# Order of the last gathers, and where the bands end, in a two-layer sparse graph kernel

**Profile.** One profiled execution on the slowest core, in us unless ns is written; L12 is line 12 of the kernel. 1 busy time (PEld: TensorE's weight loads), 2 busy tenths in 40 slices (PEclk: granted clock), 3 DMA queues, 4 the chain that ended last, 5 costly groups with the idle time before them and its releaser, 6 DMA issues. The chain is left out here.

```text
span 1338.3 us, 20940 instructions
## 1 busy us (share of the span) xinstructions
PE 894.8 (67%) x4587; PEld 520.9 (39%) x4587; DVE 1037.0 (77%) x5369; ACT 894.6 (67%) x1288; POOL 742.1 (55%) x912
## 2 busy tenths in 40 slices
PE   3676677767666676677676776677867878582442
PEld 1233344433334344444343444334434444451342
DVE  3677777787777777889888898887899887754497
ACT  5777777878777777777777787787678765110143
POOL 1344344453534537665576665566677764667760
PEclk9588877888888888887988879988788886565566
DMA  9999999999999999999999999999999981011132
GB/s 384 404 409 403 393 394 383 386 403 409 409 390 405 380 399 394 394 378 400 406 402 348 404 399 370 402 405 397 372 403 392 397 292 36 24 35 31 47 94 72
DMA packets 111476, 443.03 MB, mean 331 GB/s; under 512 B 23604, under 2 KB 64108, under 8 KB 71348
## 3 DMA queue, kind: packets, MB, share of 16 engines
q1 hardware_dynamic: 66004, 410.46, 76.9%
q0 software_dynamic: 22816, 20.92, 5.4%
q10 hardware_dynamic: 22528, 10.25, 2.7%
HBM read 441.75 MB, written 10.24 MB: 338 GB/s over the span
## 5 line engine op out<-in xcount | busy, mean ns | idle before, releaser
L948 ACT ACTIVATE signs<-arena 128x2500 bf16<-128x2500 f32 (+1 forms) x316 | 721.5, 2283 | 103.4 <-DMA arena<-in_adj_dram 88.9
L712 PE MATMUL bank<-signs,pow 128*128 128x500 bf16 (+1 forms) x1580 | 485.5, 448 | 320.1 <-ACT signs L948 317.5
L712 PEld LDWEIGHTS bank<-signs,pow 128*128 128x128 bf16 (+1 forms) x1580 | 152.0, 110 | 535.7 <-ACT signs L948 381.0
L646 POOL DMA_INDIRECT G<-in_L_gnn_item_feat_dram,jall x237 | 237.4, 1002 | 72.2 <-issue 69.5
L642 POOL DMA_INDIRECT vraw<-in_adj_dram,vix x237 | 228.6, 965 | 73.9 <-issue 70.2
L636 POOL TENSOR_TENSOR vix<-rel,tile_base 128x3 uint32<-128x3 uint32 x79 | 15.0, 190 | 329.3 <-DVE vall L1204 292.0
L612 POOL DMA_INDIRECT Gy<-y_scratch,jpair x130 | 131.7, 1013 | 42.9 <-issue 37.5
L1017 ACT ACTIVATE sq<-agg 128x2 f32<-128x2 f32 x79 | 15.9, 201 | 154.6 <-DVE agg L1228 154.4
L612 POOL DMA_INDIRECT Gy<-y_scratch,jall x78 | 77.7, 997 | 28.8 <-issue 22.5
L740 PEld LDWEIGHTS bank<-G,M 128*128 128x128 f32 x474 | 81.8, 235 | 16.5 <-issue 7.4
L799 PE MATMUL bank<-Gy,My 64*128 64x128 f32 (+1 forms) x516 | 78.5, 333 | 14.3 <-DMA Gy<-y_scratch,jpair 8.9
(11 more groups left out here) (179 smaller groups left out, 1861.2 us busy)
## 6 DMA issues: line engine op xcount, KB each, us to landing
arena<-in_adj_dram SPq DMA_DIRECT2D x312, 1250.0 KB, 18.5
own<-in_L_gnn_item_feat_dram ACTq DMA_DIRECT2D x78, 64.0 KB
y_scratch<-arena ACTq DMA_DIRECT2D x78, 64.0 KB, 7.9
arena<-in_x_dram SPq DMA_DIRECT2D x9, 512.0 KB, 16.7
out_dram<-arena SPq DMA_DIRECT2D x18, 256.0 KB
vraw<-in_adj_dram,vix POOLq DMA_INDIRECT x237, 5.8
G<-in_L_gnn_item_feat_dram,jall POOLq DMA_INDIRECT x237, 6.2
Gy<-y_scratch,jpair POOLq DMA_INDIRECT x130, 5.7
```

The lines of the kernel that those rows point to most:

```text
L646: pool.indirect_dma_start(G[r][:, q, 0:D], None, item, bass.IndirectOffsetOnAxis(ap=jall[:, t * CH + q:t * CH + q + 1], axis=0), bounds_ch ...
L712: last = nc.tensor.matmul(psM[t % 2][:, 0:CW], pow2[0:n, blk, :], src[0:n, j * CW:(j + 1) * CW], start=(blk == 0), stop=(blk == NB - 1))
L948: nc.scalar.activation(signs[k % SIGN_RING][0:n, :], piece[k % ADJ_RING][0:n, :], ACT.Sign, accum_out=sgn_all[0:n, t, p:p + 1]).then_inc(s ...
```

**Timings so far.**

| what | value |
| --- | --- |
| median of three runs | 1345.1 us (1342.46 to 1348.7) |
| the profiled execution, its own time | 1339.89 us, span 1338.3 us |
| busy, share of the span | PE 67%, DVE 77%, ACT 67%, POOL 55% |
| mean granted TensorE clock | 0.799 of full speed |
| mean traffic over the span | HBM 338 GB/s |
| last early chunk's gather issued at | 1207.48 us |
| last y's store issued at | 1201.57 us |

**Reference program.**

```
h  = item_feat @ W_item.T + b_item
x1 = layernorm(x + relu(adj @ h + x @ W_user.T + b_user))
d  = sum(adj, axis=1) ** -0.5
out = layernorm(x1 + relu((d[:, None] * adj * d[None, :]) @ x1 @ W1))
```

**Modification.** All chunks that are left are gathered in the order of the rounds: for each group of eight tiles first its left-over bands, then its last band. Each round with left-over chunks has a semaphore of its own. The first gather waits until all y are stored (before, those of `others` waited only for the bands below the last). The first four bands end one or two tiles earlier, so the last band is two tiles wider.

```diff
-    ENDS = (29, 42, 55, 67, NT)
+    ENDS = (28, 40, 53, 65, NT)
...
-        s_G2late = sem("late_rows_gathered")
+        s_G2late = {r: sem(f"late_rows_gathered{r}") for r in range(len(rounds)) if rounds[r][1] > 0}
...
                 if c in others:
-                    into, landed_at = G2late[c], s_G2late
+                    into, landed_at = G2late[c], s_G2late[round_of[c]]
...
             pool.wait_ge(s_zlate, ZPARTS)
-            for c in others:
-                gather_y(c)
             wait_stored(NT - 1)
-            for c in final:
+            for c in range(NEARLY, len(order)):
                 gather_y(c)
...
                 if c in others:
-                    pe.wait_ge(s_G2late, 16 * len(others))
+                    pe.wait_ge(s_G2late[round_of[c]], 16 * len(rounds[round_of[c]][2]))
                     gathered = G2late[c]
```

**After the run.** New time over old: 0.9835, so faster.

The changed kernel takes 1321.43 us (median of four runs, 1320.8 to 1324.8) against 1343.78 us for the kernel before (1340.76 to 1348.7): ratio 0.9835, 95% interval 0.980 to 0.987, or 22 us less. Its profiled execution has a span of 1319.2 us.

A forecast was written before the change was run, and what follows sets the result against it. Behind the stream, VectorE's chain shifted by 31.9 us (end near 1306) and GpSimd's gathers bound the kernel: some 65 gathers to 1294, then landing and 14.6 us, end near 1310. Taking 28 us off gave 1317 us, range 1309 to 1328.

The forecast's parts named there:

- VectorE's wait for its first sum lies on the path to the end and goes away: Behind the adj stream: VectorE's 31.90 us wait sets the end; with the new order it should start near 1225, not 1256.73.
- it costs nothing to hold the first late gather until all y are stored: GpSimd's first late gather: last y's store is issued at 1201.57, so the stronger store wait should cost nothing at 1208.8.
- GpSimd becomes a limit close to VectorE's: Gather queue behind the stream: 71 gathers at 1.3 us from 1208.8 end near 1301, a second limit.
- VectorE's chain, shifted by the whole wait: VectorE's rounds behind the stream: the chain, shifted by 31.9 us, would end near 1306.
- The end at 1310: Kernel end: last gather ends near 1294, then landing 2 to 3 us and 14.6 us from the last product.
- some 65 gathers end 85.2 us behind the first: GpSimd's late queue: with 23 to 27 left-over gathers instead of 31, the last of some 65 ends near 1294.
- the forecast allowed 16 us: Kernel tail: from the last gather's end near 1294 to the kernel's end near 1310.
- The rate of 1.3 us a gather for the whole queue: GpSimd behind the stream: indirect gathers issue one every 1.3 us, used to size the whole late queue.
- The 28 us of gain: Whole kernel: gain taken off the time before, as both limits lie close and GpSimd's first wait may add some us.
- the 1317 that was stated: Whole kernel: predicted time 1317 us, range 1309 to 1328; faster by over 0.5% given 0.94.
- bands two tiles sooner would let about two more iterations of four chunks go early: Early chunks: about two more iterations of four go early, leaving 23 to 27 left-over gathers instead of 31.
- The way to a slower time: Stream or iterations behind it: sooner bands add some 30 us through more chunks per tile, giving 1347 us; slower 0.03.

**Why the forecast was right, and where it was 5 us too early.**

**The main cause.** Before, the 31 gathers of the left-over bands, one every 1.3 us, stood in GpSimd's queue ahead of the gathers that the first group of eight tiles needed, and VectorE, which adds the gathered rows, sat idle for 31.90 us with all its other work done. The new order issues each group's gathers together, the first groups' first. VectorE's first sum moved from 55.2 us behind the store of the last y (1256.73 - 1201.57) to 23.2 us (1228.82 - 1205.58): the whole wait is gone. With the order and the semaphores alone the part behind that store fell from 136.7 to 118.6 us; with the semaphores alone, in the old order, it stayed at 136.6; with the sooner bands alone it was 129.2. The whole change has 113.6: the bands that end sooner add 5.0 us to what order and semaphores bring, which is four gathers less in the queue. The order without the semaphores was not run.

**Where 9 of the 32 us went.** From the first sum to the end the kernel now takes 90.4 us (1319.2 - 1228.82) where it took 81.6. The sooner bands, with one round and four chunks less, give back 2.2 (81.6 to 79.3, measured with these bands alone), and VectorE has 11.1 us of new waits for products whose rows have not landed: 81.6 - 2.2 + 11.1 = 90.5. So 31.9 - 8.8 = 23.1 us are left, and the runs show 22.4. With the 27 left-over gathers left out of the changed kernel, these waits vanish and, trace against trace, the end comes 10.9 us sooner (the medians differ by 8.3, with overlapping intervals): the queue of gathers is what ends last after the change, and VectorE's rounds are the limit behind it.

**Point by point.**

- That VectorE's wait for its first sum lies on the path to the end and goes away: right, shown by the first sum that follows without a wait.
- That it costs nothing to hold the first late gather until all y are stored: right. No gather waited for a store; the first late gather came 7.9 us behind the store, and its 0.93 us of waiting were for a gather buffer that TensorE had yet to read.
- That GpSimd becomes a limit close to VectorE's: right. VectorE's chain, shifted by the whole wait, was to end at 1306, which is 104.4 us behind the store of the last y; with the left-over gathers left out the end came at 102.7.
- The end at 1310, 108.4 us behind that store, was 5.2 us too early: 113.6 was measured in the trace. This is the step that was mis-sized, the length of GpSimd's queue. The forecast had some 65 gathers end 85.2 us behind the first; it took 89.8, and the first came 0.6 later. Two gathers more than assumed are 2.6 us. Six gathers that VectorE stretched (below) are 2.1. A second wait for such a buffer, 0.78 in place of the usual 0.30, is 0.5. The forecast had rounded up by 0.7 (65 at 1.3 are 84.5, and it took 85.2), so these come to 4.5 of the 4.6. From the last gather's end to the end of the kernel the forecast allowed 16 us and 15.9 were measured, but by luck: its terms, 2 to 3 for landing and 14.6 from the last products on, make about 17, and 2.3 and 13.6 were measured.
- The rate of 1.3 us a gather for the whole queue was too fast already in the trace of the kernel before: its last 40 gathers start 1.44 us apart (1249.10 to 1305.19). Five of them are stretched to 1.36 to 1.45 us, and two wait 1.16 and 2.79 us for TensorE to free a buffer. Timeline of GpSimd, before, one of each kind:

```profile
1286.72 1.45 POOL L612 DMA_INDIRECT Gy<-y_scratch,jpair  x1 [0.30 <-issue]
...
1300.89 0.99 POOL L612 DMA_INDIRECT Gy<-y_scratch,jpair  x1 [2.79 <-PE bank L799]
```

- The 28 us of gain were taken off 1345.1, the median of three runs; a fourth brought it to 1343.78. So the 1317 that was stated lies 4.4 us under the measured time, while the gain was 5.6 us smaller than forecast (22.4).
- That bands two tiles sooner would let about two more iterations of four chunks go early: wrong, only one. 27 chunks were left, the upper end of the 23 to 27 that the forecast allowed. The lists that the program builds show why: chunks are taken from one iteration sooner, because the wide band ends one tile sooner, but iterations with nothing ready come as often as before (eight), only at other places. 43 iterations take four chunks instead of 42.
- The way to a slower time, an end of the stream made some 30 us longer by the sooner bands: not seen. With the sooner bands alone the kernel took 1338.93 us, 0.9959 of the 1344.66 that 23 runs of the kernel before gave.

The 4 us by which the last store came later in the changed kernel's profile cannot be put down to the change: in two other kernels with the old bands, whose work up to there is the same as before, it came at 1206.48 and 1210.56 against 1201.57.

**What to carry to other kernels.**

Where one engine issues the transfers for several consumers in order, the queue should follow the order in which the consumers run; a batch that nobody needs yet holds up a consumer whose first input stands behind it, by up to its whole issue time (here 31.9 us of the 40.3 that 31 gathers take). A finer semaphore without a new order changed nothing here (1344.37 us with the semaphores alone against 1344.66, the median of 23 runs of the kernel before). When a wait is taken away, size the queue that caused it as the next limit, by its count times the time of one, stretched by what its neighbours do to it.

**What the runs showed of the hardware that was not expected.**

An indirect gather takes 1.00 us on GpSimd, but six of the 67 took 1.25 to 1.45. Each of the six started while VectorE was in the one long operation of the rounds that reads two tensors from SBUF (the sum of relu and x1, 0.68 us). Timeline of VectorE, after, two of these operations:

```profile
1255.05 0.69 DVE L1379 SCALAR_TENSOR_TENSOR arena<-arena 128x512 f32<-128x512 f32 x1
...
1264.61 0.68 DVE L1379 SCALAR_TENSOR_TENSOR arena<-arena 128x512 f32<-128x512 f32 x1
```

Timeline of GpSimd, after, at the same times:

```profile
1255.16 1.45 POOL L612 DMA_INDIRECT Gy<-y_scratch,jpair  x1 [0.30 <-issue]
...
1264.73 1.43 POOL L612 DMA_INDIRECT Gy<-y_scratch,jpair  x1 [0.30 <-issue]
```

The gather of 1255.16 starts 0.58 us ahead of the end of VectorE's operation and takes 0.45 longer than usual; that of 1264.73 0.56 ahead, 0.43 longer. In all six the gather takes longer by what is left of VectorE's operation at its start, less 0.12 or 0.13 us. The sums that read PSUM (1.28 us) leave no such mark. The other way round nothing is seen: in the twelve cases between 1225 and 1300 us where the gather started first, VectorE's operation still took 0.68 or 0.69. The other five traces fit: in them 24 more gathers started with 0.17 to 0.64 us of such an operation left, and took 0.03 to 0.51 us longer, the rest less 0.12 to 0.14. All this is read from timing; no run left these operations out.

The Trainium skill, SBUF — State Buffer, section "SBUF: two separate sides", says that a VectorE operation with two SBUF inputs and a GpSimd operation that reads SBUF contend for a port pair that is an exclusive lock, held by whichever starts first for its whole instruction. The trace agrees for the six gathers that started second (0.25 to 0.45 us longer), if a gather counts as reading SBUF, where its list of row numbers lies; it does not for the twelve VectorE operations that started second, and there the measurement decides.

The end of the stream also moved by itself: in three kernels whose work up to the last store of y is the same, that store was issued at 1201.57, 1206.48 and 1210.56 us. Differences of a few microseconds in the span have to be read from an event behind the stream.
